# Dense graph attention: one fused VectorE pass per source tile, from two rows, in place of a ScalarE bend and a VectorE add

## The chip, the core and the metric

One core of a Trainium2 chip runs the whole program. The metric is the device time of one execution in microseconds; the time quoted is the median of the runs shown. The kernel computes a network of graph layers and feed-forward layers on 3125 nodes with 256 features, all in one launch.

## The reference, cut to what matters

Two of the reference's graph layers use attention over edges. The change lies in how that attention is computed:

```python
def _gat(x, src, dst, W, a_src, a_dst, b, heads, ch, concat):
    h = (x @ W).reshape(n, heads, ch)
    es = (h * a_src).sum(-1)
    ed = (h * a_dst).sum(-1)
    e = jax.nn.leaky_relu(es[src] + ed[dst], SLOPE)        # SLOPE = 0.2
    m = jax.ops.segment_max(e, dst, num_segments=n)
    w = jnp.exp(e - m[dst])
    den = jax.ops.segment_sum(w, dst, num_segments=n)
    out = jax.ops.segment_sum(h[src] * (w / den[dst])[:, :, None], dst, num_segments=n)
    ...
# L1: _gat_conv, one head of 256. L3: _gat with 4 heads of 64, then _gat with 1 head of 256, on edges
# plus self-loops of the first 1250 nodes.
```

The kernel does this densely: for each pair of a source node and a destination node it makes the exponent, takes the exponential, multiplies it by the number of edges between the two (a 16-bit count, mostly zero), and lets TensorE sum over the sources.

## The kernel before

`dense_attention` runs three times, under the tags att1 (one head), att2 (four heads) and att3 (one head). The 3125 nodes are 25 tiles of 125. A **group** `r` is one head and five destination tiles (625 columns, `GW`); a one-head phase has 5 groups, the four-head phase 20. A **batch** `b` is five source tiles against the 625 columns of a group: 125 partitions by 5 x 625 numbers in one of four slots of `ring` (`RB = 4`). A group has five batches (q = 0 to 4), so a one-head phase has 25 and the four-head phase 100.

What each engine does, in its own program order (each engine has one queue, and an instruction waits with everything behind it):

- **ScalarE.** `rows_out(r)` (L1468, L1469) copies two rows of the group out of PSUM into `rows`: row 0 is 0.8 times the destination score, row 1 is the group's lowering term (0.2 times the destination score less the shift). `bend(b)` (L1487) makes `relu(row 0 + 0.8 * source score)` for five source tiles, one instruction of 125 x 625 each with the source score as its bias. Later it takes the exponentials of batch `b` in place (L1528), five instructions again. In the loop over b the order is: exponentials of b, `rows_out` of the next group at q = 3, `bend(b + 2)`, and at q = 1 `evict(r - 1)` (L1498 to L1505), which copies the sums of the group before out of PSUM.
- **VectorE.** `lower(b)` (L1393) adds row 1 to a whole batch, one instruction of 125 x 3125 (five of 125 x 625 for b = 0), waiting for the bends by `s_z`. `weigh(b)` (L1412) multiplies the exponentials by the edge counts in `cell`, one instruction of 125 x 3125. `look(n)` (L1365) takes a maximum over a mask of 3125 columns for one destination tile of a later group; `shift(r)` (L1375 to L1380) is four or five tiny steps; `finish` (L1420 to L1433) divides and adds the bias for five tiles. Per iteration b: `lower(b + 1)`, `weigh(b)`, the looks that are due (two in each of the first iterations, then one, and none in about the last seven of a phase), `shift` at q = 2, `finish` at q = 3 of the last head's groups from the second on. On the batches where a group meets its own self-loops, `lower` also adds an identity into the counts (L1399, five small instructions).
- **TensorE.** Sums batch b over the sources (L1598 in the one-head phases, 25 matmuls a batch, two records each; L1590 and L1592 with four heads). After q = 2 it makes the two rows of the next group (`spread`, L1555). With one head the five PSUM banks are used by every group, so the first matmuls of a group wait for the `evict` of the one before.

The two rows of a group thus go `spread` (TensorE), `rows_out` (ScalarE), and only then can the first bend, the first `lower` and all that follows be made for it.

Of the kernel before, what the change touches and what calls it, by code (L numbers as in the profile page):

```python
# [6 lines left out]
ALU = mybir.AluOpType  # L7
ACT = mybir.ActivationFunctionType
AX = mybir.AxisListType.X
F32 = mybir.dt.float32  # L10
BF16 = mybir.dt.bfloat16
I32 = mybir.dt.int32
# [4 lines left out]
P = 128  # L17
# [3 lines left out]
NPT = 125  # L21
NT = N // NPT
# [9 lines left out]
UN = 5  # L32
GW = UN * NPT
# [6 lines left out]
NB_X = 32  # L40
# [1243 lines left out]
def dense_attention(K, tag, given, heads, loops, bias_name, relu=False, to_aux=False):  # L1284
# [3 lines left out]
    nc = K.nc  # L1288
    f, NG5 = D // heads, NT // UN
    NGR = heads * NG5  # L1290
    NB, LOOKS = NGR * UN, heads * NT
    RB, CB3, MB = 4, given.CELLS, given.MASKS
# [3 lines left out]
    MM, OUTS = (2, 2) if across else (UN, 2 * UN)  # L1296
# [5 lines left out]
    with Phase(nc, tag) as ph:  # L1302
        s_cell, s_mask, cell, masks = given.s_cell, given.s_mask, given.cell, given.masks
        s_row, s_rowed, s_max, s_top, s_wide, s_rows = (ph.sem(n) for n in ("row", "rowed", "max", "top", "wide", "rows"))
        s_z, s_w, s_e, s_p, s_mm, s_out = (ph.sem(n) for n in ("z", "w", "e", "p", "mm", "out"))
        s_diag, step, s_bias = ph.sem("diag"), ph.sem("step"), ph.sem("bias")
        ring = ph.sb("ring", [P, RB, UN, GW])
        warm = ph.sb("warm", [P, 1])
        if across:
            s_turned, s_back, turned = ph.sem("turned"), ph.sem("back"), ph.sb("turned", [P, GW])  # L1310
        rows = ph.sb("rows", [P, 2, 2, GW])
        top, low = ph.sb("top", [P, heads, NT]), ph.sb("low", [P, heads, NT])
        src8, src2, dst8 = (ph.sb(n, [P, NT, 4]) for n in ("src8", "src2", "dst8"))
        s_parts = ph.sem("parts")
        bias, total = ph.sb("bias", [P, D]), ph.sb("total", [P, NT, heads])
# [11 lines left out]
        def looped(b):  # L1327

            g, q = b // UN % NG5, b % UN
            return q == g and g * UN < loops  # L1330
# [25 lines left out]
        def _(dve):  # L1356
            link = Chain(dve, step)
# [25 lines left out]
            def lower(b):  # L1383

                r = b // UN
                parts = UN if b == 0 else 1
                if b % UN == 0:
                    dve.wait_ge(s_rows, (r + 1) * 2)
                for i in range(parts):
                    n = UN // parts  # L1390
                    dve.wait_ge(s_z, b * UN + (i + 1) * n)
                    here = ring[0:NPT, b % RB, i * n:(i + 1) * n, :]
                    dve.tensor_tensor(here, here, rows[0:NPT, r % 2, 1, :].unsqueeze(1).to_broadcast([NPT, n, GW]),  # L1393
                                      ALU.add).then_inc(s_w, n)
                if looped(b):
                    dve.wait_ge(s_cell[b % CB3], (b // CB3 + 1) * 16)
                    for u in range(UN):
                        own = cell[0:NPT, b % CB3, u * (GW + NPT):u * (GW + NPT) + NPT]
                        ins = dve.tensor_tensor(own, own, K.ident[0:NPT, 0:NPT], ALU.add)  # L1399
                    ins.then_inc(s_diag, 1)  # L1400
# [38 lines left out]
            for n in range(UN):  # L1439
                look(n)  # L1440
                looked += 1
            shift(0)
            lower(0)
            done = 1
            for b in range(NB):
# [14 lines left out]
        @block.scalar  # L1460
        def _(act):

            def rows_out(r):

                act.wait_ge(s_wide, r + 1)
                if r >= 2:
                    act.wait_ge(s_w, (r - 1) * UN * UN)
                act.copy(rows[:, r % 2, :, 0:BAND], K.ps[:, 5:7, 0:BAND]).then_inc(s_rows, 1)  # L1468
                act.copy(rows[:, r % 2, :, BAND:GW], K.ps[:, 7, 0:2 * NPT].rearrange("p (j n) -> p j n", j=2)).then_inc(s_rows, 1)  # L1469

            def row_out(h, i, bank):

                tiles = min(4, NT - i * 4)
                act.wait_ge(s_row, h * 7 + i + 1)
                act.copy(srow[h][:, i * BAND:i * BAND + tiles * NPT], K.ps[:, bank, 0:tiles * NPT]).then_inc(s_rowed, 1)  # L1475

            def bend(b):

                r = b // UN
                h = r // NG5  # L1480
                if b % UN == 0:
                    act.wait_ge(s_rows, (r + 1) * 2)
                for u in range(UN):
                    s = b % UN * UN + u
                    if b >= RB:
                        act.wait_ge(s_mm, ((b - RB) * UN + u + 1) * MM)
                    act.activation(ring[0:NPT, b % RB, u, :], rows[0:NPT, r % 2, 0, :], ACT.Relu,  # L1487
                                   bias=src8[0:NPT, s, h:h + 1]).then_inc(s_z, 1)

            def evict(r):  # L1490

                h, g = r // NG5, r % NG5
                act.wait_ge(s_mm, (r + 1) * NT * MM - (MM - 1))
                if across:
                    side = r % 2 * 2
                    if r > 0:
                        act.wait_ge(s_back, r)
                    act.copy(turned[0:W, 0:BAND], K.ps[0:W, side, 0:BAND]).then_inc(s_turned, 1)  # L1498
                    act.wait_ge(s_mm, (r + 1) * NT * MM)
                    act.copy(turned[0:W, BAND:GW], K.ps[0:W, side + 1, 0:NPT]).then_inc(s_turned, 1)  # L1500
                    return
                for u in range(UN):
                    act.wait_ge(s_mm, ((r + 1) * NT - 1) * UN + u + 1)
                    act.copy(sums[0:NPT, g * UN + u, h * f:(h + 1) * f], K.ps[0:NPT, u, 0:f]).then_inc(s_out, 1)
                    act.copy(total[0:NPT, g * UN + u, h:h + 1], K.ps[0:NPT, u, f:W]).then_inc(s_out, 1)  # L1505

            def settle(r):

                h, g = r // NG5, r % NG5
                act.wait_ge(s_back, r + 1)  # L1510
                back = K.ps[0:NPT, 4, 0:UN * W].rearrange("p (u w) -> p u w", w=W)
                act.copy(sums[0:NPT, g * UN:(g + 1) * UN, h * f:(h + 1) * f], back[:, :, 0:f]).then_inc(s_out, 1)
                act.copy(total[0:NPT, g * UN:(g + 1) * UN, h:h + 1], back[:, :, f:W]).then_inc(s_out, 1)

            act.activation(warm[:, :], K.ones[:, 0:1], ACT.Exp)
            for i in range(7):
                row_out(0, i, i)
            act.wait_ge(s_parts, 3)
            rows_out(0)
            bend(0)  # L1520
            bend(1)
            for b in range(NB):
                r, q = b // UN, b % UN
                h, g = r // NG5, r % NG5
                for u in range(UN):
                    act.wait_ge(s_w, b * UN + (u + 1 if b == 0 else UN))
                    here = ring[0:NPT, b % RB, u, :]
                    act.activation(here, here, ACT.Exp, bias=src2[0:NPT, q * UN + u, h:h + 1]).then_inc(s_e, 1)  # L1528
                if q == 3 and r + 1 < NGR:
                    rows_out(r + 1)  # L1530
                if q == 1 and g in (1, 2, 3) and h + 1 < heads:
                    for j in range(3 if g < 3 else 1):
                        row_out(h + 1, (g - 1) * 3 + j, 5 + j)
                if b + 2 < NB:
                    bend(b + 2)
                if q == RB - 3 and r > 0:
                    evict(r - 1)
                if across and q == RB - 2 and r > 0:
                    settle(r - 1)
            evict(NGR - 1)  # L1540
            if across:
                settle(NGR - 1)
# [835 lines left out]
def build(nc, inp, out):  # L2378
    K = Net()
    K.nc, K.inp = nc, inp  # L2380
    ctx = ExitStack()
    with ctx:
        def sb(name, shape, dt=F32):
            return ctx.enter_context(nc.sbuf_tensor(name, shape, dt))
# [70 lines left out]
        with ExitStack() as scope:  # L2455
            given = AttentionInput(K, "att1", scope)
            node_pass(K, "gat1", ["L1_gnn_W2"], [("L1_gnn_b1", D), ("L1_gnn_att_src", D), ("L1_gnn_att_dst", D)],
                      gcn_out, act_post=attention_rows(K, 1), scores=(1, "L1_gnn_att_src", "L1_gnn_att_dst"), relu=True,
                      early=given.first, ones_cols=ones_of(K, 1))
            dense_attention(K, "att1", given, 1, NT, "L1_gnn_b2", relu=True)  # L2460
# [45 lines left out]
        add_mean(K, "res2")  # L2506


        K.slots, K.slot_gate = sb("slots", [P, 2, NT], I32), sb("slot_gate", [P, 2, NT])
        K.block_expert = sb("block_expert", [P, NB_X], I32)  # L2510
        K.sorted_x = nc.dram_tensor("sorted_x", [NB_X * TB + 2 * NPAD, D], F32).ap()
        K.sorted_y = nc.dram_tensor("sorted_y", [NB_X * TB, D], F32).ap()

# [9 lines left out]
        route_tokens(K, "route2")  # L2523
        sorted_experts(K, "ffn2", load_expert, ACT.Gelu, 8)
        combine_experts(K, "join2")


        LOOPED = 1250 // NPT
# [66 lines left out]
```

## Time and profile before

| | us |
|---|---|
| median of 3 runs | 7418.85 (7417.82 to 7422.54) |
| the profiled execution | 7411.42 |
| its span, first to last instruction | 7409.7 |
| att1, first row copy to last matmul's end | 3696 to 4025 |
| att2 | 5583 to 6658 |
| att3 | 6706 to 7072 |
| VectorE busy in the span | 4198.2 (57%) |
| ScalarE busy | 2276.3 (31%) |
| TensorE busy | 5230.5 (71%) |

The span is 1.7 us short of the profiled execution's own time, and that execution is 7.4 us under the median. The shares of the whole span say little here: the program is a string of phases with different limits, and the change touches three of them, about 1770 us together. These are to be read phase by phase: which engine has no gaps, and what ended the gaps of the others.

### The profile page before, as it was taken

Reading aid. Unit: us, or ns where it says so; the run is one execution under the profiler, and the core shown is the slowest. Engines: PE = TensorE matmul, PEld = TensorE weight load, DVE = VectorE, ACT = ScalarE, POOL = GpSimd, SP = SyncE. Lnnn points to the kernel's source line nnn. Section 1 sums busy time; section 2 is a strip of 40 time slices with the busy share of each in tenths; the row PEclk is TensorE's granted clock in tenths of the full one; section 3 lists DMA queues with packets and bytes.
Section 4 is the critical chain, followed back from the end, with each engine's and each line's share of the span. In section 5 each row is a group of like instructions: output and inputs, shape, how many; then the busy total and the mean of one; then the engine's idle time right before and its main releaser. Section 6 shows DMA issues by size and latency. Waiting matters only on the chain. (4 is left out here: it accounts for less than half of the span.)

```text
span 7409.7 us, 78067 instructions
## 1 busy us (share of the span) xinstructions
PE 5230.5 (71%) x21589; PEld 3553.7 (48%) x21589; DVE 4198.2 (57%) x6648; ACT 2276.3 (31%) x4043; POOL 1429.5 (19%) x1501
## 2 busy tenths in 40 slices
PE   0222788878888689989697927839946777767976
PEld 0000344444444366668576716728833333336764
DVE  6200399964999722232386271111127999998857
ACT  0000211112111133322264212212216777765611
POOL 0677066630666300001000000030030000000000
PEclk9655889989999799989898968859977888888978
DMA  1111433355334400014341002136534444433200
GB/s 27 27 36 35 200 101 100 110 117 227 100 101 111 72 23 8 8 42 122 105 129 44 8 4 60 49 135 183 179 108 131 155 155 154 154 107 126 86 13 17
DMA packets 379938, 679.41 MB, mean 92 GB/s; under 512 B 94754, under 2 KB 306907, under 8 KB 372156
## 3 DMA queue, kind: packets, MB, share of 16 engines
q1 hardware_dynamic: 304364, 519.11, 21.5%
q0 software_dynamic: 75344, 157.40, 8.3%
q8 instruction: 124, 2.03, 0.1%
q14 instruction: 106, 0.87, 0.0%
HBM read 503.61 MB, written 172.62 MB: 91 GB/s over the span
## 5 line engine op out<-in xcount | busy, mean ns | idle before, releaser
L605 POOL DMA_INDIRECT sum_rows_in<-rel_table,rel_row x880 | 835.5, 949 | 464.4 <-issue 236.2
L629 DVE TENSOR_SCALAR sum_hot_cell<-x_nodes 128x1500 bf16<-128x1500 f16 (+1 forms) x880 | 893.2, 1015 | 2.2 <-issue 2.2
L683 PE MATMUL ps<-sum_hot_cell,sum_hot_src 128*128 128x500 bf16 x2640 | 760.1, 393 | 186.3 <-issue 90.8
L1590 PE MATMUL ps<-att_ring,acc 125*65 125x500 f32 x1000 | 606.3, 692 | 303.3 <-DVE att_ring L1412 303.1
L552 PE MATMUL ps<-rel_diag,rel_xt 128*128 128x512 f32 x800 | 429.3, 684 | 408.4 <-ACT rel_stage L511 187.6
L688 PE MATMUL ps<-sum_rows_in,sum_hot 128*128 128x256 f32 x1760 | 584.0, 410 | 62.0 <-issue 60.5
L1598 PE MATMUL ps<-acc,att_ring 125*125 125x257 f32 x2500 | 566.6, 389 | 72.2 <-DVE att_ring L1412 44.8
L785 PE MATMUL ps<-aux,sum_wide 125*125 125x256 f32 x2500 | 577.4, 386 | 50.2 <-ACT sum_wide L734 50.2
L1528 ACT ACTIVATE att_ring<-att_ring,att_src 125x625 f32<-125x625 f32 x750 | 545.4, 803 | 125.3 <-DVE att_ring L1393 125.2
L1393 DVE TENSOR_TENSOR att_ring<-att_ring,att_rows 125x3125 f32<-125x3125 f32 (+1 forms) x162 | 512.6, 3170 | 95.6 <-ACT att_ring L1487 95.0
L1487 ACT ACTIVATE att_ring<-att_rows,att_src 125x625 f32<-125x625 f32 x750 | 547.6, 803 | 31.6 <-PE ps L1598 30.5
L1598 PEld LDWEIGHTS ps<-acc,att_ring 125*125 125x125 f32 x2500 | 479.5, 193 | 156.5 <-DVE att_ring L1412 57.8
L1365 DVE CUSTOM_DVE_ANT_0 att_masks<-att_masks,aux 125x3125 bf16<-125x3125 bf16 x150 | 510.7, 3411 | 32.5 <-ACT aux L1475 19.5
L785 PEld LDWEIGHTS ps<-aux,sum_wide 125*125 125x125 f32 x2500 | 465.7, 190 | 119.0 <-issue 53.4
L1412 DVE SCALAR_TENSOR_TENSOR att_ring<-att_ring,att_cell 125x3125 f32<-125x3125 f32 (+1 forms) x162 | 512.1, 3168 | 6.8 <-ACT att_ring L1528 5.1
L683 PEld LDWEIGHTS ps<-sum_hot_cell,sum_hot_src 128*128 128x128 bf16 x2640 | 265.6, 101 | 482.7 <-issue 290.8
L474 DVE COPY rel_stage<-ps 128x512 f32<-128x512 f32 x200 | 137.7, 691 | 607.7 <-remote 398.6
L552 PEld LDWEIGHTS ps<-rel_diag,rel_xt 128*128 128x128 f32 x800 | 161.1, 215 | 639.7 <-issue 639.0
L520 POOL DMA_INDIRECT rec_dram<-rec,addr x392 | 396.5, 1012 | 307.0 <-POOLq L116 178.4
L688 PEld LDWEIGHTS ps<-sum_rows_in,sum_hot 128*128 128x128 f32 x1760 | 315.5, 200 | 192.1 <-issue 94.3
L647 ACT COPY acc<-ps 128x256 f32<-128x256 f32 x50 | 18.6, 372 | 1137.2 <-PE ps L688 672.5
L625 DVE TENSOR_SCALAR sum_hot<-row_f,slot_dst,slot_w 128x128 f32<-128x128 f32 x880 | 309.7, 352 | 87.4 <-remote 45.1
(434 smaller groups left out, 7382.5 us busy)
## 6 DMA issues: line engine op xcount, KB each, us to landing
att_cell<-cells SPq DMA_DIRECT2D x150, 781.2 KB, 4.6
att_masks<-masks SPq DMA_DIRECT2D x150, 762.9 KB
rel_table<-rel_stage SPq DMA_DIRECT2D x50, 2048.0 KB, 6.3
ffn_w<-in_L_ffn_W SPq DMA_DIRECT2D x64, 1024.0 KB, 7.4
sum_cell<-cells SPq DMA_DIRECT2D x250, 156.2 KB, 2.3
masks<-sum_stage POOLq DMA_DIRECT2D x25, 762.9 KB, 11.9
sum_rows_in<-rel_table,rel_row POOLq DMA_INDIRECT x880
cells<-x_nodes SPq DMA_DIRECT2D x5, 2031.2 KB
```

The costliest lines, as they stand in the source:

```text
L552: pe.matmul(K.ps[:, banks[q % 4], :], xt[:, u, c, :], diag[:, c, rg * 4:rg * 4 + 4, :].rearrange("p r f -> p (r f)"), start=True, stop=Tru ...
L605: pool.indirect_dma_start(rows_in[:, b, u, :], None, table, bass.IndirectOffsetOnAxis(rows[:, k:k + 1], 0)).then_inc(gathered[b], 16)
L629: dve.tensor_scalar(hot_cell[:, b, u, :], K.columns[:, :, 0:CW], K.cell[:, k], None, ALU.is_equal).then_inc(s_hot, 1)
L683: pe.matmul(K.ps[:, bass.ds(side * 4 + j, 1), 0:BW].rearrange("p a n -> p (a n)"), hot_src[:, b, u, :], hot_cell[:, b, u, j * BW:(j + 1) * ...
L688: pe.matmul(K.ps[:, bass.ds(side * 4 + 3, 1), 0:D].rearrange("p a n -> p (a n)"), hot[:, b, u, :], rows_in[:, b, u, :], start=False, stop= ...
L785: mm = pe.matmul(K.ps[0:NPT, u, 0:D], wide[0:NPT, b, u * NPT:(u + 1) * NPT], rows[0:NPT, s, :], start=s == 0, stop=s == NT - 1)
L1393: dve.tensor_tensor(here, here, rows[0:NPT, r % 2, 1, :].unsqueeze(1).to_broadcast([NPT, n, GW]), ALU.add).then_inc(s_w, n)
L1412: dve.scalar_tensor_tensor(out=here, in0=here, scalar=1.0, in1=cell[0:NPT, b % CB3, i * n * GW:(i + 1) * n * GW], op0=ALU.min, op1=ALU.mul ...
L1487: act.activation(ring[0:NPT, b % RB, u, :], rows[0:NPT, r % 2, 0, :], ACT.Relu, bias=src8[0:NPT, s, h:h + 1]).then_inc(s_z, 1)
L1528: act.activation(here, here, ACT.Exp, bias=src2[0:NPT, q * UN + u, h:h + 1]).then_inc(s_e, 1)
L1590: pe.matmul(K.ps[0:W, side, 0:BAND], node_rows[s][0:NPT, h, :], ring[0:NPT, b % RB, v, 0:BAND], start=s == 0, stop=s == NT - 1).then_inc(s ...
L1598: pe.matmul(K.ps[0:NPT, u, 0:W], ring[0:NPT, b % RB, v, u * NPT:(u + 1) * NPT], node_rows[s][0:NPT, h, :], start=s == 0, stop=s == NT - 1) ...
```

## The change

`bend` goes, with its semaphore `s_z`. VectorE makes once per group `both` = row 0 + row 1 (a new tile of 125 x 625). `lower(b)` becomes five instructions per batch, one per source tile: `max(both + 0.8 * source score, row 1)`, which equals `relu(row 0 + 0.8 * source score) + row 1`; the source score is read from a column of `src8`, one value per partition. Each of the five waits for its part of the ring slot (`s_mm`), as the bends did, and releases one exponential (`s_w`). `top` and `low` move into a tile that is idle then (`K.gate`), and three tiles of a later phase are opened only for that phase.

```diff
-        s_z, s_w, s_e, s_p, s_mm, s_out = (ph.sem(n) for n in ("z", "w", "e", "p", "mm", "out"))
+        s_w, s_e, s_p, s_mm, s_out = (ph.sem(n) for n in ("w", "e", "p", "mm", "out"))
...
-        rows = ph.sb("rows", [P, 2, 2, GW])
-        top, low = ph.sb("top", [P, heads, NT]), ph.sb("low", [P, heads, NT])
+        rows, both = ph.sb("rows", [P, 2, 2, GW]), ph.sb("both", [P, GW])
+        idle = K.gate[:, :, :].rearrange("p t e -> p (t e)")
+        top, low = (idle[:, j * 4 * NT:(j * 4 + heads) * NT].rearrange("p (h t) -> p h t", h=heads) for j in range(2))
...
             def lower(b):
                 r = b // UN
-                parts = UN if b == 0 else 1
+                h = r // NG5
                 if b % UN == 0:
                     dve.wait_ge(s_rows, (r + 1) * 2)
-                for i in range(parts):
-                    n = UN // parts
-                    dve.wait_ge(s_z, b * UN + (i + 1) * n)
-                    here = ring[0:NPT, b % RB, i * n:(i + 1) * n, :]
-                    dve.tensor_tensor(here, here, rows[0:NPT, r % 2, 1, :].unsqueeze(1).to_broadcast([NPT, n, GW]),
-                                      ALU.add).then_inc(s_w, n)
+                    dve.wait_ge(s_parts, 3)
+                    if b > 0:
+                        dve.wait_ge(s_w, b * UN)
+                    link(dve.tensor_tensor(both[0:NPT, :], rows[0:NPT, r % 2, 0, :], rows[0:NPT, r % 2, 1, :], ALU.add))
+                for u in range(UN):
+                    if b >= RB:
+                        dve.wait_ge(s_mm, ((b - RB) * UN + u + 1) * MM)
+                    t = b % UN * UN + u
+                    dve.scalar_tensor_tensor(out=ring[0:NPT, b % RB, u, :], in0=both[0:NPT, :], scalar=src8[0:NPT, t, h:h + 1],
+                                             in1=rows[0:NPT, r % 2, 1, :], op0=ALU.add, op1=ALU.max).then_inc(s_w, 1)
...
-            def bend(b):
...
-                    act.activation(ring[0:NPT, b % RB, u, :], rows[0:NPT, r % 2, 0, :], ACT.Relu,
-                                   bias=src8[0:NPT, s, h:h + 1]).then_inc(s_z, 1)
...
-            bend(0)
-            bend(1)
             for b in range(NB):
                 r, q = b // UN, b % UN
                 for u in range(UN):
-                    act.wait_ge(s_w, b * UN + (u + 1 if b == 0 else UN))
+                    act.wait_ge(s_w, b * UN + u + 1)
                     here = ring[0:NPT, b % RB, u, :]
                     act.activation(here, here, ACT.Exp, bias=src2[0:NPT, q * UN + u, h:h + 1]).then_inc(s_e, 1)
...
-                if b + 2 < NB:
-                    bend(b + 2)
                 if q == RB - 3 and r > 0:
                     evict(r - 1)
```

## Rows read from the trace of the kernel before

**Rows 1.** The page's costliest groups: line, operation, count, busy, mean ns, idle before.

```profile
L1393 DVE TENSOR_TENSOR att_ring<-att_ring,att_rows 125x3125 f32<-125x3125 f32 (+1 forms) x162 | 512.6, 3170 | 95.6 <-ACT att_ring L1487 95.0
L1487 ACT ACTIVATE att_ring<-att_rows,att_src 125x625 f32<-125x625 f32 x750 | 547.6, 803 | 31.6 <-PE ps L1598 30.5
```

**Rows 2.** Busy per window: length, PE, PEld, DVE, ACT, POOL, granted clock, DMA.

```profile
3821.00:3884.00 63.00, 58.30 (x272) 50.00 (x271) 56.50 (x34) 38.74 (x63) 0.00 (x0) 0.97 0.38 126
...
5675.00:6165.00 490.00, 349.54 (x1275) 171.65 (x1274) 486.94 (x247) 373.40 (x556) 0.00 (x0) 0.86 0.47 154
...
7010.00:7066.00 56.00, 55.71 (x250) 47.89 (x250) 21.68 (x10) 17.64 (x37) 0.00 (x0) 0.97 0.05 15
```

**Rows 3.** Timeline of VectorE in att2: start, duration, instruction, count, idle before.

```profile
6000.86 3.41 DVE L1365 CUSTOM_DVE_ANT_0 att_masks<-att_masks,aux 125x3125 bf16<-125x3125 bf16 x1
...
6004.19 3.41 DVE L1393 TENSOR_TENSOR att_ring<-att_ring,att_rows 125x3125 f32<-125x3125 f32 x1
6007.52 3.41 DVE L1412 SCALAR_TENSOR_TENSOR att_ring<-att_ring,att_cell 125x3125 f32<-125x3125 f32 x1
```

**Rows 4.** Waits of VectorE, 5675 to 6647: total, times, longest.

```profile
DVE att_ring L1393 <- ACT att_ring L1487: 3.3, 6, 1.5
DVE att_ring L1412 <- ACT att_ring L1528: 1.3, 2, 0.7
```

**Rows 5.** Timeline of ScalarE in att1, third group.

```profile
3816.20 0.99 ACT L1468 COPY att_rows<-ps 128x1000 f32<-128x1000 f32 x1 [19.54 <-PE ps L1555]
...
3838.72 3.63 ACT L1487 ACTIVATE att_ring<-att_rows,att_src 125x625 f32<-125x625 f32 x5
3842.25 0.34 ACT L1504 COPY xt_nodes<-ps 125x256 f32<-125x256 f32 x1
```

**Rows 6.** Timeline of TensorE in att1, and its last stretch in att3.

```profile
3842.80 34.15 PE L1598 MATMUL ps<-acc,att_ring 125*125 125x257 f32 x150 [3.42 <-ACT att_total L1505]
3876.78 1.27 PE L1555 MATMUL ps<-ident,att_dst 125*128 125x125 f32 x10
...
3879.01 11.00 PE L1598 MATMUL ps<-acc,att_ring 125*125 125x257 f32 x50
...
3969.09 55.81 PE L1598 MATMUL ps<-acc,att_ring 125*125 125x257 f32 x250 [3.43 <-ACT att_total L1505]
...
7010.29 55.85 PE L1598 MATMUL ps<-acc,att_ring 125*125 125x257 f32 x250 [3.43 <-ACT att_total L1505]
```

**Rows 7.** Timeline of VectorE in att1 and att3: first lowers of groups, one finish.

```profile
3756.73 3.42 DVE L1393 TENSOR_TENSOR att_ring<-att_ring,att_rows 125x3125 f32<-125x3125 f32 x1 [4.37 <-ACT att_ring L1487]
...
3821.27 3.42 DVE L1393 TENSOR_TENSOR att_ring<-att_ring,att_rows 125x3125 f32<-125x3125 f32 x1 [7.64 <-ACT att_ring L1487]
...
3876.68 1.49 DVE L1430 SCALAR_TENSOR_TENSOR x_nodes<-xt_nodes,x_nodes 125x1280 f32<-125x1280 f32 x1
3884.28 3.41 DVE L1393 TENSOR_TENSOR att_ring<-att_ring,att_rows 125x3125 f32<-125x3125 f32 x1 [6.11 <-ACT att_ring L1487]
...
6800.65 3.42 DVE L1393 TENSOR_TENSOR att_ring<-att_ring,att_rows 125x3125 f32<-125x3125 f32 x1 [4.37 <-ACT att_ring L1487]
```

**Rows 8.** Timeline of VectorE, start of att1: five pieces of 625 and what follows.

```profile
3707.93 3.68 DVE L1412 SCALAR_TENSOR_TENSOR att_ring<-att_ring,att_cell 125x625 f32<-125x625 f32 x5
3711.53 3.41 DVE L1365 CUSTOM_DVE_ANT_0 att_masks<-att_masks,aux 125x3125 bf16<-125x3125 bf16 x1
```

**Rows 9.** VectorE by line and shape: count, busy us, mean ns, idle before.

```profile
L1393 DVE TENSOR_TENSOR att_ring<-att_ring,att_rows 125x625 f32<-125x625 f32 x15 | 11.1, 806 | 21.3 <-ACT att_ring L1487 21.3
L1412 DVE SCALAR_TENSOR_TENSOR att_ring<-att_ring,att_cell 125x625 f32<-125x625 f32 x15 | 11.0, 803 | 0.0
...
L2412 DVE TENSOR_TENSOR rel_xin<-acc,rel_bias 128x256 f32<-128x256 f32 x25 | 10.4, 416 | 0.0
...
L2538 DVE SCALAR_TENSOR_TENSOR gat_xin<-aux,gat_mv,gat_vec_L_gnn_ln_g 128x256 f32<-128x256 f32 x25 | 10.3, 480 | 0.2
```

**Rows 10.** Timeline of VectorE in the node pass before att3: five such in a row.

```profile
6669.57 2.07 DVE L2538 SCALAR_TENSOR_TENSOR gat_xin<-aux,gat_mv,gat_vec_L_gnn_ln_g 128x256 f32<-128x256 f32 x5
```

More of the change, by code:

```diff
@@ L1475, in row_out @@
                 act.copy(srow[h][:, i * BAND:i * BAND + tiles * NPT], K.ps[:, bank, 0:tiles * NPT]).then_inc(s_rowed, 1)
-            def bend(b):
[L1479 to L1486, printed above, removed]
-                    act.activation(ring[0:NPT, b % RB, u, :], rows[0:NPT, r % 2, 0, :], ACT.Relu,
-                                   bias=src8[0:NPT, s, h:h + 1]).then_inc(s_z, 1)
             def evict(r):
@@ L2506, in build @@
         add_mean(K, "res2")
-        K.slots, K.slot_gate = sb("slots", [P, 2, NT], I32), sb("slot_gate", [P, 2, NT])
-        K.block_expert = sb("block_expert", [P, NB_X], I32)
+        routed = ExitStack()
+        K.slots, K.slot_gate = (routed.enter_context(nc.sbuf_tensor(n, [P, 2, NT], dt)) for n, dt in (("slots", I32), ("slot_gate", F32)))
+        K.block_expert = routed.enter_context(nc.sbuf_tensor("block_expert", [P, NB_X], I32))
         K.sorted_x = nc.dram_tensor("sorted_x", [NB_X * TB + 2 * NPAD, D], F32).ap()
@@ L2525, in build @@
         combine_experts(K, "join2")
+        routed.close()
         LOOPED = 1250 // NPT
```

## The prediction

> **What bounds the kernel now.** I began with the page's costliest groups [rows 1]. The line that is taken out of ScalarE, L1487, is busy 547.6 us, and the VectorE line behind it, L1393, stands idle 95.6 us, nearly all of it waiting for L1487. That looks like a gain of up to 95 us for the asking. Whether it is one depends on the phase, so the second view was the busy time by windows [rows 2]. In att2, 490 us hold 486.94 us of VectorE: it is full, and ScalarE (373.40) and TensorE (349.54) are not. In a group of att1, 63 us hold 56.50 of VectorE, 38.74 of ScalarE and 58.30 of TensorE: nobody is full, so a chain across engines sets the pace. The phases need two sums.
>
> **att2 is VectorE's.** Its iteration is three passes over 3125 columns, look, lower and weigh, and the timeline has them starting 3.33 us apart with no gap [rows 3]. In all of 5675 to 6647 VectorE waited for the bends 3.3 us and for exponentials 1.3 us [rows 4]. Of the 95 us, then, hardly anything lies here, though here are 100 of the 150 batches.
>
> **att1 and att3 are a loop over three engines.** ScalarE copies the rows of a group at 3816.20 and then works without a gap until the evict at 3842.25 [rows 5]: two copies, four rounds of bends, three of exponentials. TensorE, stalled 3.42 us for that evict, does three batches in 34.15 us, then the spread (3876.78 to 3879.01), which releases the next copies [rows 6]. That is 26.05 + 0.55 + 36.2 = 63 us, the distance between first lowers (3821.27 to 3884.28) [rows 7]. VectorE has its work of a group done from 3821.27 to 3878.09 (3876.68 plus its last pass) and idles 6.11 us. ScalarE is in this loop only because of four rounds of bends.
>
> **The cost of the new lower.** Before, a batch took one instruction, 3.33 us. After, it takes five of 625 columns.
> - Splitting alone: weigh's five pieces at the start of att1 run 3707.93 to 3711.53 until the next pass starts, 3.60 us or 0.72 each, though one lasts 803 ns; neighbours overlap by 0.083 us [rows 8, 9].
> - The per-partition scalar: no attention pass on VectorE reads one now. The same operation with such a scalar and two f32 tiles is L2538, 480 ns for 256 columns, against 416 ns for L2412, which has no scalar column [rows 9]: 64 ns more. Is that hidden when several stand in a row? Five L2538 take 2.07 us, so they start (2.07 - 0.48) / 4 = 0.398 apart, again 0.083 less than one lasts [rows 10]. The 64 ns are not hidden.
> - So I take 803 + 64 - 83 = 0.784 us a piece, 3.92 a batch, **0.59 us more than now**. The bounds: 0.72 (scalar free), and 0.867 (no overlap, which no row shows). 0.784 is taken because L2538 is the same operation with the same kinds of operands, five in a row.
> - `both`: once a group, 0.806 us [rows 9], plus a wait for its own end; 0.85, bounds 0.72 and 1.0. It starts where the rows arrive, with `lower`, `weigh` and the looks behind it; ScalarE and then TensorE wait for those.
>
> The waits on `s_mm` move from ScalarE to VectorE's queue, ahead of weigh and look. They are for a slot used four batches earlier; in the sums below TensorE has finished with it over 10 us before, so I cost them at nothing, except where TensorE sets the pace anyway (the last group). If that cover were gone, weigh would come late by as much.
>
> **att2, summed.** Up to the first lower of group 1 (at 5675.00) the start is about even: the first weigh comes 0.8 us earlier, because VectorE no longer waits for ten bends in front of it, three lowers cost 1.8, `both` 0.85, and a wait of 1.5 [rows 4] goes: +0.35. From there: 95 lowers x 0.59 = 56.1, 18 `both` x 0.85 = 15.3, less the rest of the waits, 3.3 - 1.5 + 1.3 = 3.1. Sum: 56.1 + 15.3 - 3.1 + 0.35 = **+68.6 us**. Nothing covers it, since VectorE has no gap. What ScalarE no longer does (100 x 5 x 0.8 us busy) is worth the 4.6 us of waits and no more.
>
> **att1 and att3, summed.** Group 1's first lower comes 2.6 us earlier: it no longer waits for five bends (3.6 us and a hand-over) after the row copies, only for `both`, and the copies are 0.2 later. From then on VectorE needs per group 56.82 (3821.27 to 3878.09) + 5 x 0.59 + 0.85 less 0.2 for a hand-over = 60.4 us. TensorE needs five batches of 11.16 (55.81 / 5) and the spread of 2.2: 58 us [rows 6]. ScalarE's part falls to copies, five exponentials, evict. So with the bends gone **VectorE is the next that is late**, at 60.4 against 63 to 64.5 now. Groups 1 and 2: 60.4 each. Group 3 has only three looks, VectorE 53.8, and TensorE leads: from the first row-wait 8.1 us to the last weigh of the group before, four batches (44.6), spread 2.2, copies 1.4 = 56.5. The last: seven batches after the spread, less the copies and `both` = 75.5. Sum 252.8, against 3756.73 to 4024.90 = 268.2 now [rows 6, 7]: -15.4 - 2.6 = **-18 us**. att3 repeats the pattern: 6800.65 to 7066.14 is 265.5, and after it 252.8 less one diagonal step of 1.0 us: 251.8; -13.7 - 2.5 = **-16 us**.
>
> **Total:** +68.6 - 18 - 16 = **+34 us**. The profiled execution would go from 7411.4 to about 7446. The median of the runs shown lies 7.4 us above that execution, so 7418.85 + 34 = **7453 us**, 0.46% slower.
>
> **A rule weighed against the rows.** The rows have a fixed cost per piece of 0.784 - 0.651 (625 columns at the 1.042 ns that 3411 and 803 ns give for 2500 more) = 0.133 us with the scalar column, 0.069 without [rows 3, 8 to 10]. The Trainium skill, Vector Engine (DVE) Microarchitecture Reference, section 5.2 "Measured stream behaviour on trn2", gives about 75 ns per instruction after overlap, with no mention of what a scalar column adds. By it a piece would be about 0.726 us (an estimate from that page), a batch 0.30 us dearer, and the whole about 30 us less than my total. The rows without a scalar column agree with it, L2538 doesn't.
>
> **Rivals.**
> 1. *The scalar column is free in a stream of pieces* (0.72 a piece). For: plain pieces show 0.72. Against: the five L2538. att2 then costs 95 x 0.27 + 15.3 - 3.1 - 1.2 = +36.7, att1 gains 22 and att3 21: -6 us, **7413, no change**. The page's rule above gives the same. Chance 0.08.
> 2. *Faster: the freed loop pays for all.* Place: the five pieces, which have nothing but each other in the way. Between pieces of 0.72 (-6 us) and 0.784 (+34) lie 625 us of time per us of piece, so the sign turns at 0.73 and the kernel is faster by 0.2% (15 us) below 0.706. That needs neighbours to overlap by 0.1 us and a free scalar; at 0.70 it would be -19 us, **7400**. For: the pieces of lower wait for no other engine now. Against: weigh's pieces waited for nobody either, and started 0.72 apart [rows 8]. Chance 0.04.
> 3. *The gain in att1 and att3 is not had*: TensorE loses clock. Its mean granted clock is 0.97 of the full 2.4 GHz there and 0.86 in att2 [rows 2]. At 0.86 a batch would be 12.6, a group 65 us, the loop as long as now: +68.6, **7487**. Against: 56 us of matmuls without a gap held 0.97 [rows 2], and the change only shortens TensorE's stalls. Chance 0.05.
> 4. *Pieces don't overlap* (0.867, for instance because each carries a wait and a release): another 0.42 us a batch, about +50 more, **7500**. Against: weigh's pieces carried both. Chance 0.03.
> 5. *ScalarE is still in the way*, so that the change does not take it out of the loop: evict stands behind the exponentials of q = 1, which need lower(q = 1), 16 us after the rows; TensorE ends the group's last batch about 19 us after them. Were it late by 3 us a group, the one-head gains fall by about 20: **7473**. It is in the range. Chance 0.05.
>
> **How the numbers follow.** My forecast, 7453, has the remaining 0.75, with its own spread of 7437 to 7470 (piece +-0.01 gives 6 us, `both` 4, the one-head gains 8). The 0.2% around the time before, 7404 to 7434, is about what a measurement of this kernel can tell from no change. Rivals 1 and 2 and a corner of the forecast lie within it or below: faster 0.04, same 0.10, slower 0.86. The range reaches down to 7430, where the piece would be 0.75, and up to 7482, which takes rival 5 and most of a weaker gain; rivals 1 to 4 are left out (0.20).
>
> **What would show it.** In the profile after: lower's pieces at about 865 ns, five in 4.0 us, 750 of them; ScalarE busy down by 548 us to about 1730; VectorE busy up to about 4370; no VectorE wait on ScalarE in att2, and att2 longer by 69 us; in att1 the first lowers 60 us apart and TensorE's 3.42 us stall for evict gone. Pieces near 803 ns, or a start distance near 0.72, would make the forecast wrong at its main term; first lowers still 63 us apart in att1 would make the gain wrong.

## The result, and the profile after

The changed kernel takes 7447.9 us (median of 6 runs) against 7418.3 for the kernel before on the same chip: a ratio of 1.0033, 95% interval 1.0018 to 1.0048, that is 13 to 36 us slower. The forecast was 7453, +34 us.

The traces say where. I measure a phase from VectorE's last set-up step (the `src2` line) to the start of its last `finish`, plus 4.9 us for that finish. "Outside" is the rest of the span, where both kernels run the same code, the changed one with some tiles in other places.

| us | att1 | att2 | att3 | outside | span |
|---|---|---|---|---|---|
| before | 368.8 | 1075.1 | 364.7 | 5601.0 | 7409.7 |
| before, a second trace | 369.0 | 1075.0 | 368.9 | 5611.2 | 7424.0 |
| after | 347.1 | 1140.2 | 344.9 | 5613.8 | 7445.9 |
| after less the first before | -21.7 | +65.1 | -19.8 | +12.8 | +36.2 |

The three phases give +23.6 us. The 12.8 outside need not be part of the change: the second trace of the unchanged kernel has 10 of them too.

The page's groups of the changed kernel (line, operation, count, busy, mean ns, idle before), to be set beside [rows 1], and the exponentials of the kernel before, which rows 1 do not show:

```profile
L1518 ACT ACTIVATE att_ring<-att_ring,att_src 125x625 f32<-125x625 f32 x750 | 580.3, 816 | 558.7 <-DVE att_ring L1398 558.6
...
L1398 DVE SCALAR_TENSOR_TENSOR att_ring<-att_both,att_src,att_rows 125x625 f32<-125x625 f32 x750 | 598.4, 866 | 1.1
...
L1417 DVE SCALAR_TENSOR_TENSOR att_ring<-att_ring,att_cell 125x3125 f32<-125x3125 f32 (+1 forms) x162 | 512.0, 3167 | 0.0
```

```profile
L1528 ACT ACTIVATE att_ring<-att_ring,att_src 125x625 f32<-125x625 f32 x750 | 545.4, 803 | 125.3 <-DVE att_ring L1393 125.2
```

The 95.6 us that VectorE idled in front of `lower` are gone (1.1 now), and ScalarE, which idled 125.3 us in front of the exponentials before, now idles 558.7 us, all of it waiting for `lower`. The new pieces last 866 ns.

Busy time by windows of the changed kernel, columns as in [rows 2]: a group of att1, a stretch of att2, the last of att3.

```profile
3819.00:3880.00 61.00, 58.34 (x271) 50.23 (x271) 60.65 (x57) 22.66 (x37) 0.00 (x0) 0.97 0.40 132
5700.00:6190.00 490.00, 341.65 (x1194) 166.07 (x1193) 488.44 (x417) 196.79 (x287) 0.00 (x0) 0.84 0.44 145
7040.00:7096.00 56.00, 56.00 (x260) 48.52 (x259) 31.45 (x25) 13.24 (x25) 0.00 (x0) 1.00 0.10 29
```

In att2 VectorE is as full as before (488.44 of 490) with more to do; ScalarE went from 373 to 197 us and nothing came of it. In a group of att1 VectorE went from 56.50 of 63 to 60.65 of 61: it is the bound now, as forecast.

VectorE's timeline in att2 after the change, beside [rows 3]:

```profile
6000.18 3.41 DVE L1366 CUSTOM_DVE_ANT_0 att_masks<-att_masks,aux 125x3125 bf16<-125x3125 bf16 x1
...
6003.52 3.99 DVE L1398 SCALAR_TENSOR_TENSOR att_ring<-att_both,att_src,att_rows 125x625 f32<-125x625 f32 x5
6007.42 3.41 DVE L1417 SCALAR_TENSOR_TENSOR att_ring<-att_ring,att_cell 125x3125 f32<-125x3125 f32 x1
6010.74 3.41 DVE L1366 CUSTOM_DVE_ANT_0 att_masks<-att_masks,aux 125x3125 bf16<-125x3125 bf16 x1
```

From lower to weigh are 3.90 us where there were 3.33. That is 0.57 a batch, a hundred times, in a phase with no gap.

The first lowers of att1's groups, with the end of a finish and the sum of the rows between, beside [rows 7]:

```profile
3758.93 4.00 DVE L1398 SCALAR_TENSOR_TENSOR att_ring<-att_both,att_src,att_rows 125x625 f32<-125x625 f32 x5
...
3819.28 3.99 DVE L1398 SCALAR_TENSOR_TENSOR att_ring<-att_both,att_src,att_rows 125x625 f32<-125x625 f32 x5
...
3877.35 1.49 DVE L1435 SCALAR_TENSOR_TENSOR x_nodes<-xt_nodes,x_nodes 125x1280 f32<-125x1280 f32 x1
3878.76 0.80 DVE L1393 TENSOR_TENSOR att_both<-att_rows 125x625 f32<-125x625 f32 x1
3879.60 3.99 DVE L1398 SCALAR_TENSOR_TENSOR att_ring<-att_both,att_src,att_rows 125x625 f32<-125x625 f32 x5
...
3936.61 3.99 DVE L1398 SCALAR_TENSOR_TENSOR att_ring<-att_both,att_src,att_rows 125x625 f32<-125x625 f32 x5
```

Groups start 60.35, 60.32 and 57.01 us apart; before, 63 to 64.5. The finish runs straight into `both` with no idle time, where 6 us and more of waiting stood [rows 7].

TensorE and ScalarE in the same group of att1, beside [rows 5, 6]:

```profile
3812.98 11.00 PE L1586 MATMUL ps<-acc,att_ring 125*125 125x257 f32 x50
3826.64 45.28 PE L1586 MATMUL ps<-acc,att_ring 125*125 125x257 f32 x200 [2.66 <-DVE att_ring L1417]
3871.77 1.27 PE L1543 MATMUL ps<-ident,att_dst 125*128 125x125 f32 x10
...
3943.98 65.27 PE L1586 MATMUL ps<-acc,att_ring 125*125 125x257 f32 x300 [0.16 <-DVE att_ring L1417]
```

```profile
3837.79 0.37 ACT L1496 COPY xt_nodes<-ps 125x256 f32<-125x256 f32 x1 [3.11 <-PE ps L1586]
```

TensorE goes through from one group to the next in 200 records without the 3.42 us stall for the evict. The evict now waits 3.11 us for TensorE, and what TensorE still waits for is VectorE's weigh (2.66 us).

### The profile page after: what moved, and what is told of

Its sections match the earlier page's. It is cut to its first block and busy times, and to the rows that moved or that the text cites. A ratio compares the mean times of both kernels' runs of the same rounds, so it can differ in the third digit from the quotient of the medians.

```text
span 7445.9 us, 77812 instructions
## 1 busy us (share of the span) xinstructions
PE 5264.9 (71%) x21589; PEld 3566.8 (48%) x21589; DVE 4306.6 (58%) x7266; ACT 1786.4 (24%) x3293; POOL 1426.3 (19%) x1501
## 5 line engine op out<-in xcount | busy, mean ns | idle before, releaser
L1578 PE MATMUL ps<-att_ring,acc 125*65 125x500 f32 x1000 | 627.3, 715 | 345.6 <-DVE att_ring L1417 345.5
L1518 ACT ACTIVATE att_ring<-att_ring,att_src 125x625 f32<-125x625 f32 x750 | 580.3, 816 | 558.7 <-DVE att_ring L1398 558.6
L1398 DVE SCALAR_TENSOR_TENSOR att_ring<-att_both,att_src,att_rows 125x625 f32<-125x625 f32 x750 | 598.4, 866 | 1.1
L1366 DVE CUSTOM_DVE_ANT_0 att_masks<-att_masks,aux 125x3125 bf16<-125x3125 bf16 x150 | 510.7, 3411 | 30.3 <-ACT aux L1480 17.9
L1580 PEld LDWEIGHTS ps<-att_ring,acc 125*65 125x65 f32 x1000 | 161.6, 162 | 371.2 <-issue 371.2
L1578 PEld LDWEIGHTS ps<-att_ring,acc 125*65 125x65 f32 x1000 | 141.7, 163 | 365.6 <-DVE att_ring L1417 365.6
```

The lines of the kernel that those rows point to most:

```text
L1366: dve.tensor_tensor_reduce(out=masks[0:NPT, n % MB, 0:N], in0=masks[0:NPT, n % MB, 0:N], in1=srow[h][0:NPT, :], scale=1.0, scalar=-BIG, op ...
L1398: dve.scalar_tensor_tensor(out=ring[0:NPT, b % RB, u, :], in0=both[0:NPT, :], scalar=src8[0:NPT, t, h:h + 1], in1=rows[0:NPT, r % 2, 1, :] ...
L1578: pe.matmul(K.ps[0:W, side, 0:BAND], node_rows[s][0:NPT, h, :], ring[0:NPT, b % RB, v, 0:BAND], start=s == 0, stop=s == NT - 1).then_inc(s ...
```

## The experiments

All kernels are timed beside the kernel before on their own chip.

### What a piece costs: the scalar column

```diff
-    dve.scalar_tensor_tensor(out=ring[...], in0=both[0:NPT, :], scalar=src8[0:NPT, t, h:h + 1],
+    dve.scalar_tensor_tensor(out=ring[...], in0=both[0:NPT, :], scalar=0.0,
                              in1=rows[0:NPT, r % 2, 1, :], op0=ALU.add, op1=ALU.max).then_inc(s_w, 1)
```

> The changed kernel with the constant 0.0 in place of the per-partition source score in the five pieces of lower: the source score is left out of the bend, all instructions stay in number and shape. Theory (the scalar column costs about 64 ns a piece and this is not hidden): pieces of about 803 ns, 0.72 us apart, att2 shorter than in the changed kernel by 475 x 0.062 = 29 us, att1 and att3 by 3 to 6 us each, where TensorE then leads; about 7410 us in all, no longer distinguishable from before. Rival (the 64 ns belong to the add and maximum of two rows, not to the scalar): pieces stay at 866 ns and the time at 7448.

Measured: 7405.1 us, ratio to before 0.9982 (0.9973 to 0.9991). att1, att2, att3: 341.8, 1109.9, 340.5, that is 5.3, 30.3 and 4.4 us under the changed kernel. The first line is the piece's line (min/median/max ns), the others VectorE's timeline in att2:

```profile
L1398 DVE SCALAR_TENSOR_TENSOR att_ring<-att_both,att_rows x750: 791/802/814, 3701.8 to 7009.8; 125x625 f32<-125x625 f32 x188
```

```profile
6001.67 3.68 DVE L1398 SCALAR_TENSOR_TENSOR att_ring<-att_both,att_rows 125x625 f32<-125x625 f32 x5
6005.27 3.40 DVE L1417 SCALAR_TENSOR_TENSOR att_ring<-att_ring,att_cell 125x3125 f32<-125x3125 f32 x1
```

The same add and maximum of the same rows lasts 802 ns instead of 866, and five take 3.60 us instead of 3.90. So the 64 ns are the scalar column's, and they are not hidden between neighbours: 475 pieces x 0.06 = 29 us. The theory holds and the rival falls, and the time is a little under the 7410 us expected. This one term decides the sign: without it the change would have been a gain of 7 to 20 us. The Trainium skill, Vector Engine (DVE) Microarchitecture Reference, section 5.2 "Measured stream behaviour on trn2", has about 75 ns per instruction after overlap; the pieces here without a scalar column agree (0.72 us less 0.651 for the columns, 0.069), the pieces with one are at 0.13 (0.78 less 0.651).

### What a piece costs: the cutting

```diff
 def lower(b):                       # the kernel before
-    parts = UN if b == 0 else 1
+    parts = UN
```

> The kernel before, bends and all, with every lower cut into five additions of 125 x 625 instead of one of 125 x 3125. Theory (splitting alone costs 0.27 us a batch where VectorE has no gap): att2 longer by 95 x 0.27 = 26 us; att1 and att3, where VectorE idles 6 us a group, longer by 0 to 4 us each; about 7445 to 7452. Rival (neighbouring pieces cost nothing, the whole of the new lower's price is the scalar): 7418.

Measured: 7443.5 us, ratio 1.0030 (1.0019 to 1.0041). att2 1098.8, +23.7 us; att1 365.4, att3 367.0. VectorE's timeline in att2:

```profile
6002.38 3.69 DVE L1393 TENSOR_TENSOR att_ring<-att_ring,att_rows 125x625 f32<-125x625 f32 x5
6005.99 3.41 DVE L1412 SCALAR_TENSOR_TENSOR att_ring<-att_ring,att_cell 125x3125 f32<-125x3125 f32 x1
```

From lower to weigh are 3.61 us where there were 3.33 [rows 3], 0.28 a batch; 95 of them are 26.6, and 23.7 were measured. The same add over the same columns is dearer in five instructions, each with its own wait and release, than in one. So the cutting is not free, and the rival falls. In att1 (-3.4) and att3 (+2.3) no cost of the cutting shows, as far as two traces of before tell that lie up to 4.2 us apart in att3; that VectorE's idle time in front of lower [rows 7] takes it up there fits, but is not shown, and why att1 came out shorter stays open.

### What `both` costs

The line that makes `both` is dropped, and the piece reads row 0 in its place. Everything else stays.

```diff
-                    link(dve.tensor_tensor(both[0:NPT, :], rows[0:NPT, r % 2, 0, :], rows[0:NPT, r % 2, 1, :], ALU.add))
...
-                    dve.scalar_tensor_tensor(out=ring[0:NPT, b % RB, u, :], in0=both[0:NPT, :], scalar=src8[0:NPT, t, h:h + 1],
+                    dve.scalar_tensor_tensor(out=ring[0:NPT, b % RB, u, :], in0=rows[0:NPT, r % 2, 0, :], scalar=src8[0:NPT, t, h:h + 1],
```

> The changed kernel without the sum of the two rows once a group: lower's pieces read row 0 where they read both, so row 1 is left out of one side of the maximum. Theory: 0.84 us less on VectorE for each of 20 groups in att2, 16 to 17 us; in att1 and att3 0.84 for each of the two groups that VectorE paces, about 2 us each; about 20 us under the changed kernel. Rival (the step hides in the hand-over of the rows): no change from the changed kernel.

Measured: 7419.8 us, ratio 1.0002 (0.9993 to 1.0010). Against the changed kernel att2 is 17.2 us shorter, att1 4.1 and att3 1.9, 23 in all where about 20 were expected. The page's groups within att2 (5660 to 6700), first of the changed kernel, then of this one:

```profile
L1393 DVE TENSOR_TENSOR att_both<-att_rows 125x625 f32<-125x625 f32 x19 | 15.3, 807 | 0.0
```

```profile
L1397 DVE SCALAR_TENSOR_TENSOR att_ring<-att_rows,att_src 125x625 f32<-125x625 f32 x470 | 374.6, 862 | 0.0
```

The sums that are gone were 15.3 us busy, and 17.2 us are gone from att2, 0.86 to 0.91 for each of 19 or 20. The piece itself is as dear as before (862 ns), so the price of the piece does not hang on `both` being the tile that it reads.

The three terms of att2 are now each measured alone: cutting 23.7, scalar column 30.3, `both` 17.2, together 71.2. The phase grew by 65.1. The remaining 6 us go the other way and fit the waits that went: 4.6 us of [rows 4], and after a waited lower the next pass also starts late (in the trace of before, at 5675.00, 3.53 us after it instead of 3.33). That last part was not tried by itself.

### Each half of the change alone

The fused pass is used in the two one-head phases only, or in att2 only; the other phases keep `bend` and the single lower.

```diff
+        fused = not across              # one-head phases only; "fused = across" for att2 only
...
+                for u in range(UN if fused else 0):
...
+            if not fused:
                 bend(0)
                 bend(1)
```

> The change in att1 and att3 alone; att2 keeps bends on ScalarE and one lower of 3125 columns. Theory (the one-head phases gain by themselves, about 20 us each in the trace of the changed kernel, and all the loss is att2's): 7418 - 40 = 7378 us, faster than both kernels. Rival (part of the gap between the two kernels lies outside the three phases and comes with the change, 10 us in the one trace of each): 7388.

> The change in att2 alone; att1 and att3 keep bends and the single lower. Theory: att2 +65 us, nothing else moves: 7484 us. Rival (as for the other half): 7494.

Measured: one-head phases only, 7388.7 us, ratio 0.9962 (0.9948 to 0.9976), -28 us; att2 only, 7491.8 us, ratio 1.0097 (1.0081 to 1.0112), +75 us. By phases, against the first trace of before: -22.0, +3.4, -19.6 for the first, and +0.1, +64.9, +1.5 for the second. Busy time by windows in att2 with the second kernel:

```profile
5700.00:6190.00 490.00, 339.84 (x1215) 167.21 (x1214) 488.44 (x422) 200.08 (x292) 0.00 (x0) 0.84 0.43 144
```

It is the row of the changed kernel again: VectorE 488.44 of 490, ScalarE freed to 200 and idle. So the change is two changes with opposite signs, and the loss comes only from the phase in which VectorE is full. The half with a gain is faster than both kernels.

By their medians both halves lie nearer to the rival's numbers (7388.7 beside its 7388, 7491.8 beside its 7494), 8 to 11 us above the theory's, but the intervals (7378 to 7399 and 7477 to 7500) rule out neither. The phases of their traces fit the theory: -38 and +66 us. The difference lies outside the three phases (5610.5 and 5615.5 us, 5601.0 in the first trace of before). The rival blames that on the tiles that the change moves. But the kernel with lower in pieces, which has the tiles of before, has 5617.5 there, and the unchanged kernel itself was traced once more:

> The kernel before once more, unchanged, for a second trace of it. In the six traces so far the span outside the three attention phases, where the code is the same, lies between 5601 us (the one trace of before) and 5617 us. Theory (that part varies from execution to execution by 10 us or more): this trace has another value outside, and the same att1, att2 and att3 as the first within 4 us. Rival (the changed tiles make the rest slower): 5601 again, within 3 us.

Its one trace has 5611.2 outside, with att1, att2 and att3 at 369.0, 1075.0 and 368.9; att3, 4.2 us longer than in the first trace, is just over the 4 expected. So the time outside differs by 10 us between two executions of the same kernel, and the moved tiles are not needed to explain it. These 10 us lie ahead of att1: its set-up ends 3661.5 us into the first trace and 3672.1 into the second. That the moved tiles cost nothing is not shown by this: the two halves add up to +47 us and the whole is +30, each with an interval of 10 us or more to either side. Why the halves and the whole differ by 17 us stays open.

### The gain of the one-head phases without the fused pass

My prediction put ScalarE's four rounds of bends in the loop. The wait that ended late there was TensorE's, for the evict, which stood right behind the last of those rounds. A theory of queue order says that the loop opens as well if the evict only moves ahead of the bends, with nothing taken from ScalarE and nothing put on VectorE:

```diff
 for b in range(NB):                 # the kernel before, ScalarE
...
-                if b + 2 < NB:
-                    bend(b + 2)
                 if q == RB - 3 and r > 0:
                     evict(r - 1)
+                if b + 2 < NB:
+                    bend(b + 2)
```

> The kernel before, with nothing changed on VectorE; only ScalarE's order: the evict of the group before now stands ahead of the bends of q = 3 and no longer behind them. Theory (the one-head phases are paced by a loop in which the evict stands behind four rounds of bends): TensorE's four stalls of 3.42 us for the evict nearly go in att1 and in att3, groups come 59 to 60 us apart and no longer 63, att1 and att3 shorter by about 13 us each, att2 unchanged; about 7390 us. Rival (the loop is set by the row copies and the first bends in front of VectorE's first lower): groups stay 63 us apart, 7417.

Measured: 7384.7 us, ratio 0.9955 (0.9940 to 0.9970). att1 is 21.6 us shorter and att3 17.6. ScalarE's and TensorE's timelines in att1, beside [rows 5, 6]:

```profile
3827.79 3.63 ACT L1528 ACTIVATE att_ring<-att_ring,att_src 125x625 f32<-125x625 f32 x5
3831.32 0.35 ACT L1504 COPY xt_nodes<-ps 125x256 f32<-125x256 f32 x1
```

```profile
3806.38 1.27 PE L1555 MATMUL ps<-ident,att_dst 125*128 125x125 f32 x10
...
3820.88 43.73 PE L1598 MATMUL ps<-acc,att_ring 125*125 125x257 f32 x200 [1.28 <-DVE att_ring L1412]
3864.45 1.27 PE L1555 MATMUL ps<-ident,att_dst 125*128 125x125 f32 x10
```

The evict's first copy runs straight behind the exponentials, the stall of 3.42 us is gone, and the spreads start 58.07 us apart: TensorE is full but for 1.28 us. That is about the one-head gain of the whole change (-21.7 and -19.8), from an order of two lines. The theory holds and the rival falls. The cause I gave, four rounds of bends in ScalarE's part of the loop, was sufficient but not the smallest: one round, at one place in the queue, was enough.

The gain is larger than the 13 us that I expected for each phase, which were about the four stalls alone (13.7 us). The other 7.9 us of att1's 21.6 are matmuls that ran faster. In the group above, the last four batches take 43.73 us; in the kernel before they took 34.15 [rows 6] and, for the batch ahead of the long stall, 11.10:

```profile
3828.28 11.10 PE L1598 MATMUL ps<-acc,att_ring 125*125 125x257 f32 x50 [1.27 <-DVE att_ring L1412]
```

Windows of the kernel before behind that stall, then of this kernel behind its wait of 1.28 us, columns as in [rows 2], show the granted clock:

```profile
3842.80:3843.80 1.00, 1.00 (x3) 0.81 (x4) 1.00 (x1) 1.00 (x8) 0.00 (x0) 0.50 0.18 75
3842.80:3848.00 5.20, 5.20 (x18) 4.31 (x19) 5.20 (x7) 4.24 (x13) 0.00 (x0) 0.72 0.29 120
3848.00:3876.78 28.78, 28.78 (x134) 24.93 (x133) 28.51 (x20) 7.95 (x11) 0.00 (x0) 1.00 0.47 151
```

```profile
3820.88:3826.00 5.12, 5.12 (x24) 4.45 (x25) 5.12 (x3) 5.12 (x8) 0.00 (x0) 1.00 0.57 170
```

Behind the idle 3.42 us TensorE began at 0.50, the lower level of 1.2 GHz, and did 18 matmul records in 5.2 us; without the stall it stays at 1.00, 2.4 GHz, and does 24 in 5.12. So each stall cost its own length and then about 2 us more.

What I had not expected is att2, 10.2 us longer. VectorE's waits for bends in the whole of att2, first of the kernel before (5584 to 6655), then of this one (5563 to 6644):

```profile
DVE att_ring L1393 <- ACT att_ring L1487: 12.1, 8, 7.2
```

```profile
DVE att_ring L1393 <- ACT att_ring L1487: 19.6, 17, 7.2
```

The bends behind the evict now come too late, in 17 places where it was 8. VectorE is otherwise full there, so such waits are paid; they make up 7.5 of the 10.2 us, and I didn't follow the rest. So the order should change in the one-head phases only:

```diff
+                if not across and q == RB - 3 and r > 0:
+                    evict(r - 1)
                 if b + 2 < NB:
                     bend(b + 2)
-                if q == RB - 3 and r > 0:
+                if across and q == RB - 3 and r > 0:
                     evict(r - 1)
```

> The kernel before with the evict ahead of the bends of q = 3 in att1 and att3 alone; att2 keeps its order, VectorE's program is that of before. Theory (the evict's place is what the one-head phases lose by, and in att2 the earlier evict only delayed bends): att1 and att3 at 347 us each as with the evict first everywhere, att2 at 1075 to 1078; 7417 - 41 = 7376 us, as fast as the change in the one-head phases alone or faster, with no work moved. Rival (the 10 us that att2 took more there were not the order's): att2 at 1085, 7386.

Measured: 7362.6 us beside 7406.7 for the kernel before on that chip, ratio 0.9942 (0.9928 to 0.9957), -44 us. att2 is 1072.0, 13.3 us less than with the evict first everywhere; att1 and att3 keep their gain (347.1, 347.5). TensorE's timeline in att1:

```profile
3813.70 43.72 PE L1600 MATMUL ps<-acc,att_ring 125*125 125x257 f32 x200 [1.28 <-DVE att_ring L1412]
3857.26 1.27 PE L1557 MATMUL ps<-ident,att_dst 125*128 125x125 f32 x10
```

The loop is the same as in the run before it, and the loss in att2 was the order's own. This ratio is the lowest of all and beats both kernels; its interval overlaps that of the evict first everywhere, and it is the phases (-42.1 us in sum against -29.1) that tell the two apart: 0.9942 against 1.0033 is 68 us of 7418 less than with the fused pass. And it moves no work to another engine.

## Why the prediction was right

The direction held (+30 measured, +34 forecast), and so did the mechanism: att2 pays, att1 and att3 gain. The closeness of the totals is partly luck. The three phases of the traces give +23.6 us, 11 under the forecast's +68.6 - 18 - 16, and the rest of the +30 is, as far as the traces tell, time outside them. The terms one by one:

- **The piece.** Forecast 0.784 us apart and about 865 ns long; the rows have 3.90 us for five, 0.78, and 866 ns. That the scalar column costs 64 ns which neighbours don't hide, read from one line of another phase [rows 9, 10], is shown by the immediate in its place (0.72 apart, 802 ns). Rivals 1 and 2 fall with it, and rival 4 by the 3.90.
- **`both`.** Forecast 0.85 each; 17.2 us for all of att2's.
- **att2.** Forecast +68.6, measured +65.1. Each batch cost 0.57 rather than 0.59, some 2 us in all; at the start of the phase and after the waits, a little more came back than I had taken. VectorE has no wait on ScalarE left there, as forecast: the view of its waits is empty from 5660 to 6700.
- **att1 and att3.** Forecast -18 and -16, measured -21.7 and -19.8. First lowers were forecast 60.4, 60.4 and 56.5 us apart and are 60.35, 60.32 and 57.01. The third is near for a wrong reason. I gave that group three looks, 53.8 us of VectorE, and let TensorE lead at 56.5. It has four (at 3886.83, 3897.40, 3907.96 and 3919.52), and with 3.33 us for the fourth VectorE's own sum is 57.1; it is VectorE that has no gap there, 56.70 of 57.01 us, and TensorE that waits (1.98 us at 3886.97):

```profile
3879.60:3936.61 57.01, 55.03 (x263) 47.41 (x263) 56.70 (x53) 21.47 (x36) 0.00 (x0) 1.00 0.29 89
```

  The step that was mis-sized is the last one, 75.5 us: from the last of these lowers (3936.61) to TensorE's end (4009.25) it is 72.6. I had taken 11.16 us a batch from 55.81 us [rows 6], a stretch that began behind a stall of 3.43 us and held the slow matmuls that follow one; the seven batches after the spread now take (4009.25 - 3932.82) / 7 = 10.92. And 1.6 us of att1's gain lie ahead of all batches: the first look starts 6.21 us behind the set-up instead of 7.85. Whether the change brings that stays open; the unchanged kernel's own att3 has 6.22 in one trace and 7.84 in the other.
- **The next that is late.** VectorE, with the finish running into `both` without a gap and 60.65 of 61 us busy. Rival 5 (the evict still in the way) falls: the evict waits 3.11 us for TensorE. Rival 3 (TensorE's clock) falls: the windows show 0.97 and 1.00 where the rows of before had 0.97. The clock went the other way: it fell behind the stalls of the kernel before, and the change took the long ones of 3.42 us away.
- **One sum.** By the prediction's own 625 us per us of piece, a piece of 0.726 us instead of 0.784 takes 36 us off its total, not the 30 given there.

Two of the signs that I named came out otherwise. ScalarE's busy time was to fall to about 1730 and is 1786; VectorE's was to rise to about 4370 and is 4307:

```profile
PE 5264.9 (71%) x21589; PEld 3566.8 (48%) x21589; DVE 4306.6 (58%) x7266; ACT 1786.4 (24%) x3293; POOL 1426.3 (19%) x1501
```

I had subtracted and added group totals. A busy time counts the overlap of neighbours once: lower's 750 pieces of 866 ns would be 650 us and stand as 598.4. And the exponentials, now released 0.78 us apart, no longer overlap as they did: 580.3 us for work that is the same (five in 3.94 us in att2, where in the kernel with the single lower and the evict first five take 3.63). Neither is on the path.

The forecast is thus right for its own reasons in att2, and in att1 and att3 for a reason that was wider than needed: the evict's place in ScalarE's queue alone gives as much. That the change in the medians agrees with the forecast to 4 us proves little, since the time outside the phases varies by more.

## What to carry to other kernels

Sum a change phase by phase: idle time in front of a line is worth something only where the waiting engine is not full, and here 83 of the 95 us of idle time were in two phases and two thirds of the added work in the third. An operation that needs a scalar per partition turns one broadcast pass into many pieces, and each piece pays its start, its scalar column and, per group, its preparation; price these from rows in which several such pieces stand in a row. Before work is moved off an engine, look which instruction the others wait for and what stands ahead of it in its queue: putting that one first may give the whole gain with no work moved, and it costs where what it delays feeds a full engine, as in att2.

## What the runs showed of the hardware

A scalar column read per partition adds 64 ns to a VectorE piece of 125 x 625 f32 (802 to 866), and five in a row pay it in full (3.60 to 3.90 us).

The part of the span outside the three phases lasted between 5593.8 and 5617.5 us in the ten traces, both ends from kernels that leave the tiles as before. That is 0.3% of the whole, nearly as much as the change is worth.

A stall of 3.42 us in att1 cost TensorE more than its length: behind it the granted clock was 0.50 (1.2 GHz) from 3842.80 to 3843.80 and 0.72 on the mean to 3848.00, and 1.00 (2.4 GHz) after that; four such stalls came to 13.7 us of idle time and 7.9 us of slower matmuls. Without them TensorE ended att1 with 10.92 us a batch instead of 11.16, and in the last 56 us of att3 its granted clock was 1.00, where the same stretch of before, begun behind a stall of 3.43 us, had 0.97 [rows 2, 6].
